# Node stages in groups of four tiles, the norm on GpSimd, Relu moved into a copy, and 44 MLP groups kept in SBUF

## The edit

- Rows go in 98 groups of four tiles (392 tiles, the last nodes padded), all unrolled, with phases ordered by `in_turn`; the work of a group is placed by the lag before each phase.
- The norm's factors are as before; the scaling itself goes to GpSimd, one `tensor_scalar` a tile, and the Relu goes into ScalarE's copy out of PSUM.
- The mean of edge attributes is a GpSimd product with 1/degree, turned by a transpose; the diagonal is gone.
- In `after_attention` ScalarE takes the features out of PSUM instead of VectorE, and the target scores stay in SBUF. In `after_mlp` the two products of 128 columns are one of 256.
- 44 of the 98 groups of MLP activations stay in SBUF through the MLP; the other 54 go through HBM.
- 1/degree stays in SBUF for the last layer.

```diff
+def in_turn(count, *phases):
+    for step in range(count + max(lag for lag, _ in phases)):
+        for lag, body in phases:
+            if 0 <= step - lag < count:
+                body(step - lag)
...
+class Norm4:
...
+    def stats(self, dve, g, x):
+        s = g % self.slots
+        for q in range(Q4):
+            ins = self.nc.vector.bn_stats(self.st[:, s, q, :], x[:, q, :])
+        ins.then_inc(self.parts, 1)
+        dve.wait_ge(self.parts, g + 1)
+        for q in range(Q4):
+            ins = self.nc.vector.bn_aggr(self.mv[:, s, q, :], self.st[:, s, q, :])
+        ins.then_inc(self.stats_ready, 1)
+    def root(self, act, g):
+        s = g % self.slots
+        act.wait_ge(self.stats_ready, g + 1)
+        self.nc.scalar.activation(self.sd[:, s, :], self.mv[:, s, :, 1], ACT.Sqrt, bias=self.c["eps"][:, :]).then_inc(self.sd_ready, 1)
...
+    def apply(self, pool, g, out, x, done):
+        s = g % self.slots
+        pool.wait_ge(self.ready, g + 1)
+        for q in range(Q4):
+            ins = self.nc.gpsimd.tensor_scalar(out[:, q, :], x[:, q, :], self.rs[:, s, q:q + 1], self.nb[:, s, q:q + 1], ALU.mult, ALU.add)
+        ins.then_inc(done, 1)
...
 # after_attention
+            def output(g):
+                pe.wait_ge(at_ready, g + 1)
+                if g >= 1:
+                    pe.wait_ge(x1_ready, g)
+                for q in range(Q4):
+                    ins = nc.tensor.matmul(ps_y[:, q * C:(q + 1) * C], at[:, g % D, q * P:(q + 1) * P], c["wo"][:, :], start=True, stop=True)
+                ins.then_inc(y_ps, 1)
...
-            pipelined(pe, rows, (1, output), (0, turn_sums), (6, features), (5, turn_hidden))
+            in_turn(GROUPS, (4, features), (3, turn_hidden), (1, output), (0, turn_sums))
...
+            def residual(g):
+                s = g % B
+                dve.wait_ge(biased, g + 1)
+                dve.wait_ge(y_ps, g + 1)
...
+                nc.vector.tensor_tensor(x1[:, s, :, :], tiles4(ps_y[:, :]), x[:, s, :, :], ALU.add).then_inc(x1_ready, 1)
+                dve.wait_ge(x1_ready, g + 1)
+                norm.stats(dve, g, x1[:, s, :, :])
-            pipelined(dve, rows, (2, residual), (7, spread), (4, lambda s: norm.factors(dve, s)))
+            in_turn(GROUPS, (1, lambda g: norm.factors(dve, g)), (0, residual))
...
+            def copy_sums(g):
+                act.wait_ge(a_ps, g + 1)
+                if g >= D:
+                    act.wait_ge(y_ps, g - D + 1)
+                nc.scalar.activation(at[:, g % D, :], ps_a[:, :], ACT.Copy).then_inc(at_ready, 1)
...
-            pipelined(act, rows, (1, copy_sums), (5, relu), (6, copy_hidden), (3, lambda s: norm.root(act, s)))
+            in_turn(GROUPS, (4, take), (3, relu), (1, lambda g: norm.root(act, g)), (0, copy_sums))
...
 # before_mlp
+                nc.gpsimd.tensor_tensor(mean[:, g % D, :, :], ea[:, s, :, 0:C],
+                                        c["rdeg"][:, g * Q4:(g + 1) * Q4].unsqueeze(2).broadcast_to([P, Q4, C]), ALU.mult).then_inc(mean_ready, 1)
...
-            pipelined(pe, rows, (6, linear), (4, turn_hidden), (1, turn_attributes))
+            in_turn(GROUPS, (3, linear), (2, turn_hidden), (1, turn_attributes))
...
-            pipelined(dve, rows, (0, degrees), (0, moments), (8, statistics), (2, lambda s: norm.factors(dve, s)))
+            in_turn(GROUPS, (5, statistics), (1, lambda g: norm.factors(dve, g)), (0, degrees), (0, moments))
...
-            pipelined(act, rows, (3, relu), (7, relu_z), (5, copy_hidden), (2, copy_attributes), (1, lambda s: norm.root(act, s)))
+            in_turn(GROUPS, (4, relu_z), (3, relu), (1, lambda g: norm.root(act, g)), (2, copy_attributes))
...
 # mlp_layer
+            for g in range(GROUPS):
+                if g >= D:
+                    pe.wait_ge(y_ready, g - D + 1)
+                if not kept(g):
+                    pe.wait_ge(z_got[place[g] % B], 16 * (place[g] // B + 1))
+                of = zres[:, g // 2, :] if kept(g) else z[:, place[g] % B, :]
+                nc.tensor.matmul(ps[:, g % D, :], c["wnext"][:, :], of, start=True, stop=True).then_inc(product, 1)
...
 # after_mlp
-            pipelined(act, rows, (0, normalise), (5, relu), (7, copy_hidden), (9, copy_far), (3, lambda s: norm.root(act, s)))
+            in_turn(GROUPS, (6, take_far), (4, relu), (1, lambda g: norm.root(act, g)), (0, normalise))
...
-            pipelined(pe, rows, (0, turn), (6, turn_hidden), (8, linear))
+            in_turn(GROUPS, (5, linear), (4, turn_hidden), (1, turn))
...
-            pipelined(dve, rows, (1, residual), (4, lambda s: norm.factors(dve, s)), (9, own_rows))
+            in_turn(GROUPS, (4, own_rows_), (1, lambda g: norm.factors(dve, g)), (0, residual))
```

More of the change, by code:

```diff
@@ L1304, in _, with tiles4, given_rows @@
                 act.wait_ge(y_put[s], 16 * len(range(s, GROUPS, Q4)))
-def after_attention(nc, w, c, t, rows):
+def in_turn(count, *phases):
[3 more added lines that the diff above has]
+                body(step - lag)
+def tiles4(ap):
+    return ap.rearrange("p (q c) -> p q c", q=Q4)
+def given_rows(ap, width, g):
+    at = g * Q4 * width
+    whole = bass.AP(tensor=ap.tensor, offset=at, ap=[[TN * width, P], [1, Q4 * width]])
+    if g < FULL:
+        return [(slice(0, P), whole)]
+    most = bass.AP(tensor=ap.tensor, offset=at, ap=[[TN * width, 112], [1, Q4 * width]])
+    rest = bass.AP(tensor=ap.tensor, offset=112 * TN * width + at, ap=[[TN * width, 15], [1, Q4 * width]])
+    return [(slice(0, 112), most), (slice(112, 127), rest)]
@@ L1310, in after_attention, with turn4 @@
+def turn4(nc, c, ps, of):
+    for q in range(Q4):
+        ins = nc.tensor.transpose(ps[:, q * P:(q + 1) * P], of[:, q, :], c["ident"][:, :])
+    return ins
+def after_attention(nc, w, c, t, node_er):
     with ExitStack() as ctx:
         k_ = Kit(nc, "n1", ctx)
[L1312 to L1321, removed]
+        B, D = 6, 2
@@ L1328, in _ @@
             sp.wait_ge(cleared, 1)
[L1329 to L1338, removed]
@@ L1350, in _, with load @@
-            stored(sp, rows, out_done, 2)
-            sp.wait_ge(padded, 64)
+            def load(g):
+                s = g % B
+                if g >= B:
+                    sp.wait_ge(a_ps, g - B + 1)
+                sp.dma_start(a[:, s, :, :], a_rows[:, g * Q4:(g + 1) * Q4, :]).then_inc(a_got[s], 16)
+                if g >= B:
+                    sp.wait_ge(x1_ready, g - B + 1)
+                for part, rows in given_rows(w["x"], C, g):
+                    sp.dma_start(x[part, s, :, :].rearrange("p q c -> p (q c)"), rows).then_inc(x_got[s], 16)
@@ L1353, in _ @@
+            for s in range(B):
+                sp.wait_ge(x1_put[s], 16 * len(range(s, GROUPS, B)))
+                sp.wait_ge(f_put[s], 16 * len(range(s, GROUPS, B)))
         @block.gpsimd
         def _(pool):
[L1355 to L1359, removed]
@@ L1360, in _, with bias, apply @@
-            pipelined(pool, rows, (1, bias))
+            nc.gpsimd.memset(x[:, :, :, :], 0.0).then_inc(cleared, 1)
+            def bias(g):
+                s = g % B
+                pool.wait_ge(x_got[s], given_by(g, B))
+                nc.gpsimd.tensor_tensor(x[:, s, :, :], x[:, s, :, :], c["bo"][:, :].unsqueeze(1).broadcast_to([P, Q4, C]), ALU.add).then_inc(biased, 1)
+            def apply(g):
+                if g >= B:
+                    pool.wait_ge(h_ps, g - B + 1)
+                norm.apply(pool, g, hid[:, g % B, :, :], x1[:, g % B, :, :], hid_ready)
@@ L1362, in _ @@
+            in_turn(GROUPS, (2, apply), (0, bias))
         @block.tensor
         def _(pe):
[L1364 to L1376, removed]
-                ins.then_inc(y_ps, 1)
@@ L1379, in turn_hidden, with turn_sums @@
[L1379 to L1390, removed]
+            def turn_sums(g):
+                pe.wait_ge(a_got[g % B], 16 * (g // B + 1))
+                if g >= 1:
+                    pe.wait_ge(at_ready, g)
+                turn4(nc, c, ps_a, a[:, g % B, :, :]).then_inc(a_ps, 1)
@@ L1395, in _ @@
         @block.vector
         def _(dve):
[L1397 to L1409, removed]
@@ new lines, in relu, with take @@
+            def relu(g):
+                act.wait_ge(h_ps, g + 1)
+                if g >= D:
+                    act.wait_ge(f_ps, g - D + 1)
+                nc.scalar.activation(hidt[:, g % D, :], ps_h[:, g % D, :], ACT.Relu).then_inc(hidt_ready, 1)
+            def take(g):
+                s = g % B
+                act.wait_ge(f_ps, g + 1)
+                if g >= B:
+                    act.wait_ge(f_put[s], 16 * (g // B))
+                two = ps_f[:, g % D, :, 0:2 * QW].rearrange("p b (h c) -> p b h c", c=QW)
+                nc.scalar.activation(feat[:, s, :, :].rearrange("p (b h) c -> p b h c", h=2), two[:, :, :, 0:FEAT], ACT.Copy)
+                nc.scalar.activation(node_er[:, g * Q4 * H1:(g + 1) * Q4 * H1].rearrange("p (b h c) -> p b h c", b=2, h=2),
+                                     two[:, :, :, FEAT:FEAT + H1], ACT.Copy).then_inc(f_ready, 1)
```

(156 more changed lines are left out.)

440 lines of the change are left out of this document (210 added, 230 removed).

## The program it belongs to

```python
h = relu(layernorm(x)); x = x + attention(h, edges)      # L0: softmax over all edges, sums by source, @ Wo
h = relu(layernorm(x)); x = x + gat(h, edges)            # L1: softmax by target
h = relu(layernorm(x)); x = x + mlp(h, edge_attr)        # L2: concat(h, mean of edge_attr, u) @ W0, then
                                                         #     three times relu -> batch norm over the nodes
h = relu(layernorm(x)); x = x + sage(h, edges)           # L3: concat(h, mean of h[neighbours]) @ W3 + b
```

## The kernel as it stood

| what | value |
|---|---|
| median time | 5054.82 us |
| profiled execution: time, span | 5060.96 us, 5059.1 us |
| busy share PE, DVE, ACT, POOL | 67%, 55%, 45%, 41% |
| HBM read, written | 576.22 MB, 471.02 MB |
| second `mlp_layer` (3886 to 4034 us) | PE 109.90, ACT 75.89 us busy, DMA share 1.00, 344 GB/s |
| `n_a` reaching PE, idle of PE before `n_ps_a` in `after_attention` | 130.1 us |
| POOL TENSOR_TENSOR 128x384, 128x512 | 998 ns, 1222 ns |
| POOL AFFINE_SELECT 128x128 | 282 ns |
| BATCH_NORM_AGGREGATE of one tile (DVE); Sqrt of three values (ACT) | 160 ns; 287 ns |
| `n_y` ACTIVATE 128x384; transpose of `n_y` per tile (74.4 us in 391) | 704 ns; 0.19 us |

### One profiled run, no edit

How to read it: one execution, slowest core, us unless ns; L and a number is a source line. 1 busy time by engine, 2 the same in 40 slices (tenths; PEclk the granted TensorE clock), 3 DMA queues, 4 the chain that set the end, 5 groups by cost and what they waited for, 6 DMA issues and landing times. The chain is left out here.

```text
span 5059.1 us, 94400 instructions
## 1 busy us (share of the span) xinstructions
PE 3411.0 (67%) x17044; PEld 2716.0 (54%) x17045; DVE 2803.1 (55%) x8482; ACT 2289.6 (45%) x5463; POOL 2092.9 (41%) x2221
## 2 busy tenths in 40 slices
PE   0126666666639987668999357677766666666666
PEld 0113333465538876667999346555532255555665
DVE  6955666444444337775555664577754466652222
ACT  0004444555526656662000023388854477765443
POOL 0017777577743332224777333200000022227777
PEclk9978999867769999997555589999999989996666
DMA  9808999888848977775333168666669966655554
GB/s 215 210 25 265 294 293 293 274 256 255 250 139 284 287 255 234 236 236 153 107 107 107 47 198 248 193 179 178 178 232 315 324 202 216 217 202 163 155 151 123
DMA packets 819059, 1049.37 MB, mean 207 GB/s; under 512 B 107800, under 2 KB 645151, under 8 KB 816858
## 3 DMA queue, kind: packets, MB, share of 16 engines
q1 hardware_dynamic: 571874, 580.50, 37.2%
q10 hardware_dynamic: 176008, 283.20, 17.3%
q0 software_dynamic: 70976, 183.89, 13.0%
HBM read 576.22 MB, written 471.02 MB: 207 GB/s over the span
## 5 line engine op out<-in xcount | busy, mean ns | idle before, releaser
L843 ACT ACTIVATE n_hid<-n_x,n_nb,n_rs 128x128 f32<-128x128 f32 x1564 | 655.1, 482 | 379.5 <-DVE n_nb L836 352.0
L816 DVE BATCH_NORM_STATS2 n_st<-n_x 128x6 f32<-128x128 f32 x1564 | 353.7, 282 | 195.0 <-DMA n_x<-in_x_dram 185.7
L795 PE MATMUL l_ps<-l_m,l_hot 128*128 x1568 | 344.8, 396 | 162.7 <-DVEq L781 161.7
L1116 PE MATMUL sc_ps<-sc_q,sc_hot_t 128*128 x1568 | 330.0, 383 | 169.4 <-ACTq L1097 168.8
L958 PE MATMUL n_ps_o<-all_wall,n_hidt 128*128 128x400 f32 (+1 forms) x782 | 333.5, 569 | 162.2 <-DVE n_o L976 162.1
L2238 POOL DMA_INDIRECT l_m<-all_P,l_pay x391 | 385.7, 986 | 127.0 <-issue 91.5
L1484 POOL DMA_INDIRECT gf_f<-all_feat,gf_pay x392 | 375.9, 959 | 124.9 <-issue 119.2
L936 POOL DMA_INDIRECT n_ea<-all_ea_by_edge,n_idx x392 | 371.9, 949 | 133.7 <-issue 119.1
L1057 POOL DMA_INDIRECT sc_kv<-all_kv,sc_pay x392 | 374.3, 955 | 120.0 <-issue 117.2
L795 PEld LDWEIGHTS l_ps<-l_m,l_hot 128*128 128x128 f32 x1568 | 304.1, 290 | 204.1 <-issue 202.9
L1116 PEld LDWEIGHTS sc_ps<-sc_q,sc_hot_t 128*128 128x128 f32 x1568 | 293.4, 274 | 206.5 <-issue 205.1
(11 more groups left out here) (377 smaller groups left out, 7733.4 us busy)
## 6 DMA issues: line engine op xcount, KB each, us to landing
all_kv<-n_o SPq DMA_DIRECT2D x130, 396.0 KB, 3.5
all_sums<-bs_y ACTq DMA_DIRECT2D x98, 514.0 KB, 4.3
n_x<-in_x_dram SPq DMA_DIRECT2D x260, 192.0 KB, 2.4
n_x<-all_x SPq DMA_DIRECT2D x260, 192.0 KB, 2.5
mlp_z<-all_turned SPq DMA_DIRECT2D x260, 192.0 KB, 4.1
all_turned<-mlp_y ACTq DMA_DIRECT2D x260, 192.0 KB, 4.1
sc_q<-all_q SPq DMA_DIRECT2D x98, 272.0 KB, 4.9
all_q<-n_o SPq DMA_DIRECT2D x130, 204.0 KB, 4.2
```

The source lines that it names most:

```text
L795: nc.tensor.matmul(ps[:, bass.ds(node[q], width)], hot[:, h, q, :], flat[:, bass.ds(tile[q], width)], start=False, stop=True, skip_group_c ...
L816: ins = nc.vector.bn_stats(self.st[0:p, h, k, :], x[0:p, k, :])
L843: ins = self.nc.scalar.activation(out[0:s.p, k, :], x[0:s.p, k, :], ACT.Relu, bias=self.nb[0:s.p, s.h, k:k + 1], scale=self.rs[0:s.p, s.h, ...
L1116: nc.tensor.matmul(ps[:, bass.ds(tile[s], QW)], hot_t[:, h, s * P:(s + 1) * P], flat[:, bass.ds(node[s], QW)], start=False, stop=True, ski ...
```

## A guess before measuring

Bounds named: ScalarE and VectorE before the MLP, DMA then TensorE in the MLP layers, waits between engines in the other two stages. Minus 98, minus 70, plus 50, minus 5 and some 12 gave minus 135: 4,920 us, range 4,790 to 5,010.

## Measured

The edit saved 6.8% of the run time.

The changed kernel takes 4712.37 us, median of four runs (4706.24 to 4718.21), against 5053.25 us before: a ratio of 0.9323, 95% interval 0.9307 to 0.9339. The profiled execution took 4714.05 us, span 4712.3 us.

What follows compares the result with a forecast made beforehand.

Steps and rivals of the forecast that it cites:

- The new turn between the engines: After the attention and after the MLP: add, statistics, root, copy or normalise, product in a chain, 5.0 and 4.8 us a group.
- the term for statistics and aggregates: In the turn of a group after the attention: 1.13 and 0.64 plus 0.2 us of waits for four tiles.
- +50 after the attention: Stage after the attention: about 5.0 us a group, 98 times, makes 490 us where 440 stand, plus 50.
- engines that overlap better and both stages near 400 us: After the attention and after the MLP: better overlap than the chain allows, time near 4,790 us; no chance of its own.
- The 12 us for small loads that go away: Small loads, stage not named: their removal gives some 12 us.
- forecast at -5 us: Stage after the MLP: a turn of 4.8 us a group makes 470 us, minus 5.
- An MLP layer was put at 113 us: MLP layers: bytes fall to 54/98, TensorE's 109 us become the bound, about 113 a layer, minus 70 together.
- -98 us were forecast: Before the MLP: VectorE keeps 3.2 us a group, 3.4 with waits; 98 groups make about 335 us, minus 98.
- The rival on the slow side: The two turn-limited loops: TensorE pauses, clock falls, GpSimd slows; three stages reach 500 us or more, 5,090 us; slower had 0.09.
- the 0.3 to 0.45 assumed: Before the MLP: GpSimd's us a tile, judged by a small operation's 282 ns, its share staying below VectorE's.

## Review

### Why the prediction was wrong

**The main cause of the gain was not the work that changed hands.** With the norm, the diagonal and the features given back to ScalarE and VectorE in the new kernel, it took 4703.28 us, ratio 0.9318, where the change has 0.9323; the stages after the attention, before the MLP and after the MLP stayed at 426, 344 and 392 us. What gained is, first, the frame in which the groups run: unrolled code, groups of four tiles, other lags and another order of phases. Second, keeping 44 of 98 groups in SBUF is worth 75 us: without it the kernel took 4780.09 us (0.9469). The rest of the 341 us, some 265, belongs to the frame as a whole, with the merged product and the values kept in SBUF between stages, which were not given back; these parts were not taken out one by one. How far it goes the old kernel shows: with its loops unrolled it took 4958.69 us (0.9813), and with its stores put two groups later in SyncE's queue, so that the loads come earlier, 4813.38 us (0.9537). That is a gain of 234 us without one of the new operations, and it comes within 34 us of the changed kernel with no group kept.

**The new turn between the engines was rightly seen and wrongly sized.** The prediction said that ScalarE's root of one group stands before its copy of the next, so that add, statistics, root, copy, product and add follow one another. Putting the root behind the copy, with nothing taken away, cut the stage after the attention from 426 to 331 us and the one after the MLP, where the normalising ACTIVATE stands in place of the copy, from 392 to 330. But the turn was put at 5.0 and 4.8 us, and it takes 4.13 and 3.86:

| us, after the attention | forecast | measured, start to start |
|---|---|---|
| add | 0.72 | 0.72 |
| statistics and aggregates of four tiles, with waits | 1.97 | 1.32 |
| root | 0.29 | 0.21 |
| copy, product, hand-overs | 1.97 to 2.07 | 1.88 |

The step that failed is the term for statistics and aggregates, 1.97 us forecast and 1.32 measured, 0.65 of the 0.87 us too much. Mean durations of instructions that follow one another were added, four times 282 ns and four times 160 ns, with 0.2 us of waits. Such durations overlap: the four aggregates take 0.38 us and not 0.64, and the wait between the two kinds is 0.04 us where 0.15 stood before. The row of the statistics in the kernel before had it: 387 instructions of 282 ns, but 87.8 us busy, 227 ns apiece, so busy time is not the sum of the durations. The excess of 0.87 us, 98 times, is 85 us, and it turned -30 into +50 after the attention. After the MLP the excess is 0.94 us a turn, again with 1.32 us for the statistics.

The prediction had named this outcome as a case of its own, engines that overlap better and both stages near 400 us, but put the time there at 4,790 us. By its own terms, 90 and 70 us off 4,920, that case comes to 4,760, so the lower end of its range stood 30 us too high. The 12 us for small loads that go away do not show: all other stages together went from 3341 to 3346 us.

The Trainium skill, ScalarE: Activation LUTs, section "What ACT_TABLE_LOAD costs", says that ACTIVATEs back to back overlap by some 93 ns. The trace of the changed kernel agrees: the ACTIVATE of the features lasts 0.60 us and the next starts 0.49 us after it. Where ScalarE never waits the records overlap by more, 0.53 us (below). The Trainium skill, VectorE: DVE Perf Modes, section "The TRN2 errata — SBUF-src ops pay a fixed extra latency per instruction", gives an fp32 `tensor_tensor` add of N columns (N+151)/0.96 ns, by which 512 columns take an estimated 691 ns. The trace agrees: the add here, with one operand in PSUM, has 0.69 us.

**What the old stage after the MLP lost was not asked.** It was forecast at -5 us and fell by 87. The size of the turn explains why the new stage is at 392 us and not at 470. Why the old one stood at 479 is another matter: the prediction spoke of waits between engines, and it was the order of SyncE's queue. The load of a group stood behind a store that waited for ScalarE two steps earlier, so two steps took 6.92 us. In that stage ScalarE stood idle 98 us, in 112 waits, before the normalising ACTIVATE until a load landed; in the changed kernel it never waits there for a load. Unrolling alone left the stage at 479 us; putting the stores two groups later as well brought it to 366.

**An MLP layer was put at 113 us and takes 94.** The bound was named rightly, TensorE instead of DMA: in the changed kernel it is busy 85 to 87 of 94 us and waits for data 0.6 us in both layers together. But the 109 us busy in the old layer were taken for TensorE's need. There it stood idle 30 of 149 us until data landed, and its records do not overlap across such a wait. TensorE's timeline, kernel before, then after:

```profile
3774.08 1.56 PE L2023 MATMUL mlp_ps<-mlp_z,all_wnext 128*128 128x384 f32 x4 [0.25 <-DMA mlp_z<-all_turned]
...
3785.78 0.91 PE L2023 MATMUL mlp_ps<-mlp_z,all_wnext 128*128 128x384 f32 x2 [0.17 <-DMA mlp_z<-all_turned]
```

```profile
3640.33 1.02 PE L2115 MATMUL mlp_ps<-mlp_z,all_wnext 128*128 128x512 f32 x2
3641.19 1.02 PE L2115 MATMUL mlp_ps<-kept_z,all_wnext 128*128 128x512 f32 x2
```

Before, two products after a wait are 0.91 us, and four, 1.56: the second two add 0.65 us, and 131 times that is 85 us, not 109 (an estimate from these lines). After, a group's two products are recorded as 1.02 us and the next two start 0.86 us behind them. With no group kept, DMA is full again and the same products show 106 us; with data at hand 85. So busy time of a starved engine is too high a bound. Of the 119 us that both layers and their batch norms gained, 75 come from the kept groups; larger transfers and unrolled code go with the rest, which no run split.

**Before the MLP -98 us were forecast, and it is -116: near, by luck.** VectorE was named as the bound, with 3.2 us a group and its waits 3.4. It is busy 230 of 329 us, 2.35 us a group, with the same durations added up; a group takes 3.26 us because of a ring between ScalarE's rectifying copy, TensorE's products and the Relu of z, read from the timeline and not cut open by a run. With the work given back to ScalarE and VectorE the stage is as short. Unrolling the old kernel brought 30 us and earlier loads 21; four tiles for three brought 22 in the new frame. Some 40 us are not assigned: the old division of labour with three tiles in the new frame was not run.

**The rival on the slow side did not come.** It was 5,090 us, if TensorE paused over a third of the time, its granted clock fell from 0.97 and GpSimd took over 1 us a tile. TensorE is busy 295 of 415 us after the attention and 304 of 387 after the MLP, so it pauses less than a third of the time, and its granted clock is 0.98 in both. GpSimd takes 0.448 us a tile, the upper end of the 0.3 to 0.45 assumed, which the waits hide.

### What to carry to other kernels

Before giving work of a busy engine to another, ask what ends that engine's waits: here 92 to 144 us of ScalarE's time a stage could come or go unseen, while the order of two phases in its program was worth 155 us. Walk the ring of waits in a timeline and add start to start. For a forecast use a group's busy time divided by its count, not its mean duration, where the instructions follow one another, and check that the engine was not starved. In a queue that issues in order, count how many steps lie between the wait of a store and the use of the load behind it.

### What the runs showed of the hardware

- In the MLP layers nearly the same bytes moved at 337 to 344 GB/s in transfers of 192 KB (1,536 bytes a partition) and at 393 to 402 GB/s in transfers of 256 KB (2,048 bytes), with the DMA share near 1.0 in both. The unrolled old kernel, with 192 KB, came to 349 to 361 GB/s. The size was not changed alone.
- Recorded lengths on a ScalarE that never waits grow: the normalising ACTIVATE of 128x384 has 0.71 us where it waits for data and 1.13 us where ScalarE has no gap, though the next one starts 0.60 to 0.61 us after it in both. There only the distance of the starts tells the cost.
- GpSimd's `tensor_scalar` with two factors a partition takes 448 ns for 128x128 in float32, and four in a row 1.74 us, more than the 1,274 ns of one `tensor_tensor` on the same 128x512.
